# Two successive input LayerNorms on one set of statistics, in a two-layer retention kernel

### What does this kernel compute?

```python
def _layernorm(x, axis=-1, eps=1e-05):
    m = jnp.mean(x, axis=axis, keepdims=True)
    v = jnp.var(x, axis=axis, keepdims=True)
    return (x - m) / jnp.sqrt(v + eps)

xn = _layernorm(x)
# attention stack on X = xn, for each of 2 layers:
Xn = layernorm(X, ln1_w[i], ln1_b[i])           # rsqrt(var + 1e-5) * w + b
Q, K, V = Xn @ WQ[i], Xn @ WK[i], Xn @ WV[i]    # 8 heads of 16
Q, K = rotate(Q), rotate(K)
Yh = ((Q @ K.T) * decay_mask) @ V
G = silu(Xn @ WG[i])
Y = G * groupnorm(Yh) @ WO[i] + X
X = silu(layernorm(Y, ln2_w[i], ln2_b[i]) @ ffn_w1[i] + ffn_b1[i]) @ ffn_w2[i] + ffn_b2[i] + Y
# beside it, from xn: h = silu(xn @ wg.T) * (xn @ wu.T); side = h @ wd.T
out = x + X + side
```

### Which lines change?

With mean m and variance v of a row of x, the second norm of the first has mean zero and variance v/(v+e), so that the two together are (x-m) / sqrt(v(1+e) + e*e). GpSimd now makes both roots, of v+e and of v(1+e)+e*e, from one set of statistics in three operations (`input_roots`), and `ln1_norm` of layer 0 reads `xall` directly. `lin[0]` is still made for the residual and for the side FFN, later in VectorE's list. `input_plus_bias`, which overwrites `xall`, waits for both normalisations. TensorE multiplies zeros (`warm_up`) ahead of the vector transpose, and once behind it. The masks move to SyncE's queue. The calls of all four engines and the assignment of PSUM buffers are in a new order.

```diff
-UNITS = [(0, 0), (0, 1), (0, 2), (0, 3), (1, 0), (0, 4), (1, 1), (0, 5), (1, 2), (0, 6), (1, 3), (0, 7), (1, 4), (1, 5), (1, 6), (1, 7)]
+UNITS = [(0, 0), (0, 1), (0, 2), (0, 3), (1, 0), (0, 4), (1, 1), (0, 5), (0, 6), (1, 2), (0, 7), (1, 3), (1, 4), (1, 5), (1, 6), (1, 7)]
...
             sp.dma_start(rows_of(xall, 0), rows_of(x_v, 0)).then_inc(ld_x[0], 16)
+            sp.dma_start(msk[:, :], masks).then_inc(ld_msk, 16)
...
-            act.dma_start(msk[:, :], masks).then_inc(ld_msk, 16)
...
             nc.scalar.activation(act_warm[:, :], half[:, 0:1], ACT.Silu)
+            x_affine(0)
             side_input(0)
-            x_affine(0)
-            side_weight_out(0)
             x_affine(1)
+            gate(0)
             values(0)
...
+            nc.gpsimd.memset(grow[:, :, 0:1], 1.0)
+            nc.gpsimd.memset(grow[:, :, 1:2], 1.0 + EPS)
+            nc.gpsimd.memset(eps0[:, :, 0:1], EPS)
+            nc.gpsimd.memset(eps0[:, :, 1:2], EPS * EPS).then_inc(half_ready, 1)
...
+            def input_roots(j):
+                need(ln_mv[0], j + 1)
+                nc.gpsimd.tensor_tensor(vv[:, j, :, :], mv[0][:, j, :, 1:2].broadcast_to([P, T, 2]), grow[:, :, :],
+                                        ALU.mult).then_inc(ln_grown, 1)
+                need(ln_grown, j + 1)
+                nc.gpsimd.tensor_tensor(ve0[:, j, :, :], vv[:, j, :, :], eps0[:, :, :], ALU.add).then_inc(ln_eps[0], 1)
+                need(ln_eps[0], j + 1)
+                nc.gpsimd.tensor_tensor(rs0[:, j, :, :], ve0[:, j, :, :], half[:, 0:2 * T].rearrange("p (t a) -> p t a", a=2),
+                                        ALU.pow).then_inc(ln_rstd[0], 1)
...
             def input_plus_bias(j):
                 need(ln_done[0], j + 1)
+                need(ln_done[1], unit_of(0, j) + 1)
...
-            ln_root(0, 0)
-            ln_root(1, 0)
-            ln_root(0, 1)
-            ln_root(1, 1)
-            ln_root(0, 2)
+            input_roots(0)
+            input_roots(1)
             rotate_sum(0)
...
             def ln1_norm(u):
                 s, j = UNITS[u]
                 need(x_turned, u - BUF + 1)
-                ln_normalise(1, u, nrm[u % BUF], rows_of(lin[s], j))
+                need(ln_rstd[s], j + 1)
+                if s == 0:
+                    ln_normalise(1, nrm[u % BUF], rows_of(xall, j), mv[0][:, j, :, :], rs0[:, j, :, 1:2])
+                else:
+                    ln_normalise(1, nrm[u % BUF], rows_of(lin[1], j), mv[1][:, j, :, :], rs[1][:, j, :].unsqueeze(2))
...
+            nc.vector.memset(pe_warm[:, :], 0.0).then_inc(warm_ready, 1)
             input_stats(0)
+            ln1_norm(0)
             input_norm(0)
-            ln1_stats(0)
+            vec_out()
             input_stats(1)
-            ln1_norm(0)
             centre_values(0)
-            input_norm(1)
-            vec_out()
-            ln1_stats(1)
-            input_stats(2)
-            side_weight_scale(0)
-            side_weight_scale(1)
             ln1_norm(1)
             rotate_cos(0)
             rotate_sin(0)
...
+            def warm_up(times):
+                need(warm_ready, 1)
+                for _ in range(times):
+                    mm(SC[:, 3, 0:P], pe_warm[:, :], pe_warm[:, :], start=True, stop=True)
...
+            warm_up(11)
+            vec_turn()
+            warm_up(1)
+            x_turn(0)
+            pe.wait_ge(vec_ready, 1)
+            project_gate(0)
+            pe.wait_ge(xT_ready, 1)
             side_turn(0)
-            vec_turn()
-            x_turn(0)
             project(0, 0)
             project(0, 1)
-            pe.wait_ge(vec_ready, 1)
-            side_weight_turn(0)
             x_turn(1)
-            pe.wait_ge(xT_ready, 1)
-            side_turn(1)
-            pe.wait_ge(sw_ready, 1)
-            side_weight_turn(1)
             project(1, 0)
             project(1, 1)
-            pe.wait_ge(snT_ready, 2)
+            pe.wait_ge(g_ready, 1)
             qk_turn(0)
...
```

More of the change, by code:

```diff
@@ L351, in _ @@
[L351 to L354, removed]
+            side_input(1)
+            gate(1)
+            scores_copy(0)
+            qk_evacuate(1)
+            x_affine(2)
+            scores_copy(1)
+            side_weight_out(0)
+            y_square(0)
+            side_weight_out(1)
+            x_affine(3)
+            y_square(1)
+            side_silu(0, 0)
+            values(2)
             side_silu(0, 1)
-            y_square(1)
@@ L357, in _ @@
-            x_affine(3)
-            values(2)
-            side_silu(0, 2)
             qk_evacuate(2)
             values(3)
-            side_silu(1, 0)
+            side_silu(0, 2)
+            gate(2)
+            scores_copy(2)
+            gate(3)
             y_affine(0)
+            qk_evacuate(3)
             ffn_silu(0, 0)
-            side_silu(1, 1)
             ffn_silu(0, 1)
[L367 to L371, removed]
@@ L372, in _ @@
             scores_copy(3)
             y_square(2)
+            y_affine(1)
+            side_input(2)
+            y_square(3)
             x_affine(4)
+            x_affine(5)
             ffn_silu(1, 0)
-            x_affine(5)
+            side_weight_out(2)
             values(4)
-            y_square(3)
             ffn_silu(1, 1)
             qk_evacuate(4)
+            gate(4)
             values(5)
-            gate(4)
+            y_affine(2)
             scores_copy(4)
             qk_evacuate(5)
+            ffn_silu(2, 0)
@@ L404, in _ @@
[L404 to L407, removed]
+            ffn_silu(2, 1)
+            x_affine(7)
+            x_affine(8)
+            values(6)
+            y_affine(3)
+            side_silu(1, 0)
+            qk_evacuate(6)
+            ffn_silu(3, 0)
+            values(7)
+            y_square(5)
+            values(8)
+            ffn_silu(3, 1)
+            scores_copy(6)
+            qk_evacuate(7)
+            qk_evacuate(8)
+            side_silu(1, 1)
@@ L408, in _ @@
+            scores_copy(7)
+            gate(6)
+            y_square(6)
+            x_affine(9)
+            side_silu(1, 2)
+            gate(7)
+            y_square(7)
             y_affine(4)
-            x_affine(8)
+            x_affine(10)
+            scores_copy(8)
+            gate(8)
             ffn_silu(4, 0)
             ffn_silu(4, 1)
-            side_silu(2, 1)
[L413 to L417, removed]
@@ L418, in _ @@
-            side_silu(2, 2)
[L419 to L424, removed]
-            side_input(4)
[L426 to L433, removed]
+            side_silu(2, 0)
+            values(9)
+            x_affine(11)
+            qk_evacuate(9)
@@ new lines, in _ @@
+            y_affine(5)
+            y_square(8)
+            ffn_silu(5, 0)
+            ffn_silu(5, 1)
+            y_affine(6)
+            ffn_silu(6, 0)
+            scores_copy(9)
+            y_affine(7)
+            ffn_silu(6, 1)
+            ffn_silu(7, 0)
+            qk_evacuate(10)
+            values(10)
+            y_square(9)
+            gate(9)
+            ffn_silu(7, 1)
+            scores_copy(10)
+            y_affine(8)
+            side_silu(2, 1)
+            x_affine(12)
@@ L434, in _ @@
+            side_silu(2, 2)
+            values(11)
+            ffn_silu(8, 0)
+            y_square(10)
+            gate(10)
+            qk_evacuate(11)
+            gate(11)
+            ffn_silu(8, 1)
+            x_affine(13)
+            side_input(3)
+            values(12)
+            gate(12)
+            scores_copy(11)
+            side_input(4)
+            qk_evacuate(12)
+            y_affine(9)
             side_silu(3, 0)
-            x_affine(11)
-            gate(9)
-            y_affine(7)
@@ L451, in _ @@
             side_silu(4, 0)
[L452 to L461, removed]
+            y_affine(10)
+            ffn_silu(10, 0)
+            values(13)
+            ffn_silu(10, 1)
+            values(14)
+            qk_evacuate(13)
             side_input(5)
             side_silu(4, 1)
-            gate(12)
@@ L465, in _ @@
-            values(12)
-            y_affine(10)
+            y_affine(11)
+            qk_evacuate(14)
             side_silu(4, 2)
[L468 to L478, removed]
+            scores_copy(13)
             ffn_silu(11, 0)
             ffn_silu(11, 1)
-            qk_evacuate(14)
@@ L498, in _ @@
-            y_affine(13)
-            side_silu(6, 0)
-            scores_copy(15)
+            y_affine(12)
+            y_square(14)
+            gate(14)
+            values(15)
+            side_silu(5, 2)
+            qk_evacuate(15)
+            side_silu(6, 0)
+            ffn_silu(12, 0)
+            scores_copy(15)
+            y_affine(13)
+            ffn_silu(12, 1)
+            y_square(15)
+            ffn_silu(13, 0)
+            ffn_silu(13, 1)
+            gate(15)
+            side_silu(6, 1)
@@ new lines, in _ @@
+            residual_plus_bias(6)
+            rotate_sum(10)
+            residual_plus_bias(7)
```

(279 more changed lines are left out.)

1025 lines of the change are left out of this document (393 added, 632 removed).

### What does the profiler show before the change?

One profiled execution on the slowest core, in us unless ns is written; L12 is line 12 of the kernel. 1 busy time (PEld: TensorE's weight loads), 2 busy tenths in 40 slices (PEclk: granted clock), 3 DMA queues, 4 the chain that ended last, 5 costly groups with the idle time before them and its releaser, 6 DMA issues.

```text
span 207.6 us, 5571 instructions
## 1 busy us (share of the span) xinstructions
PE 191.1 (92%) x2074; PEld 158.9 (77%) x2074; DVE 161.4 (78%) x498; ACT 99.1 (48%) x261; POOL 142.0 (68%) x164
## 2 busy tenths in 40 slices
PE   0378798999999999989999999999999999999994
PEld 0155675787887789788888888978778986989994
DVE  1679999999999998997698957869953898683530
ACT  1216445385546564625563476243777046263340
POOL 3535589889969997886976498498444867846500
PEclk9999999999999999999999999999999999999999
DMA  6995000000000000001000000000000000000010
GB/s 104 299 254 153 2 3 0 3 2 3 5 2 3 0 3 0 3 0 30 0 3 27 0 3 0 3 25 5 0 0 3 18 12 5 0 25 3 2 52 27
DMA packets 14195, 5.62 MB, mean 27 GB/s; under 512 B 6724, under 2 KB 13656, under 8 KB 14168
## 3 DMA queue, kind: packets, MB, share of 16 engines
q1 hardware_dynamic: 10760, 4.80, 8.7%
q10 hardware_dynamic: 3408, 0.46, 1.6%
HBM read 4.21 MB, written 1.05 MB: 25 GB/s over the span
## 4 chain that ended last, share of the span: by engine, by line
PE 66%; DVE 21%; POOL 6%; issue 3%; DMA 2%; ACT 1%; DVEq 0%; POOLq 0%
PE X L1269 11%; PE X L1259 10%; PE SC L1187 7%; PE SC L1217 6%; PE X L1231 6%; PE X L1294 5%; PE X L1285 4%; PE X L1286 4%; DVE sc L753 3%; DVE nrm L700 3%; PE X L1196 3%; PE X L1243 3%; DVE rsin L737 2%; DVE lin L700 2%; POOL rs L533 2%
## 5 line engine op out<-in xcount | busy, mean ns | idle before, releaser
L545 POOL TENSOR_TENSOR grs<-gsum,half 128x16 f32<-128x16 f32 x16 | 46.6, 2913 | 6.9 <-DVE gsum L767 6.9
L316 ACT ACTIVATE hT<-X,vcol 128x256 f32<-128x256 f32 x64 | 26.7, 472 | 14.9 <-PE X L1259 14.6
L1259 PE MATMUL X<-y2T,w 128*128 128x256 f32 x128 | 33.2, 388 | 0.0
L1269 PE MATMUL X<-w,hT 128*128 128x128 f32 x256 | 32.6, 276 | 0.0
L753 DVE TENSOR_TENSOR sc<-SC,msk 128x512 f32<-128x512 f32 x48 | 31.3, 680 | 1.6 <-PE SC L1217 1.5
L1269 PEld LDWEIGHTS X<-w,hT 128*128 128x128 f32 x256 | 30.7, 192 | 0.9
L533 POOL TENSOR_TENSOR rs<-ve,half 128x2 f32<-128x2 f32 x40 | 28.7, 716 | 3.1
L568 POOL TENSOR_TENSOR sc<-scraw,msk 128x512 f32<-128x512 f32 x16 | 20.8, 1298 | 11.9 <-ACT scraw L293 11.9
L539 POOL TENSOR_TENSOR qk<-rcos,rsin 128x512 f32<-128x512 f32 x16 | 20.6, 1287 | 11.2 <-DVE rsin L737 11.0
L1187 PE MATMUL SC<-wqkv,xT 128*128 128x384 f32 x64 | 25.1, 517 | 1.2 <-ACT xT L261 1.2
L1259 PEld LDWEIGHTS X<-y2T,w 128*128 128x128 f32 x128 | 22.5, 190 | 4.8 <-issue 0.8
(11 more groups left out here) (69 smaller groups left out, 362.1 us busy)
## 6 DMA issues: line engine op xcount, KB each, us to landing
w<-in_L_attn_ffn_w SPq DMA_DIRECT2D x4, 256.0 KB, 4.5
out<-xall SPq DMA_DIRECT2D x8, 128.0 KB, 1.8
xall<-in_L_attn_X SPq DMA_DIRECT2D x4, 128.0 KB, 4.4
rot<-in_rotation SPq DMA_DIRECT2D x2, 256.0 KB, 4.5
xall<-in_L_attn_X SPq DMA_DIRECT2D x1, 512.0 KB, 6.2
msk<-in_masks ACTq DMA_DIRECT2D x1, 193.0 KB, 3.3
qint<-in_L_ffn_w_gate SPq DMA_DIRECT2D x1, 192.0 KB, 5.2
qint<-in_L_ffn_w_up SPq DMA_DIRECT2D x1, 192.0 KB, 5.3
```

The costliest lines, as they stand in the source:

```text
L316: h = nc.scalar.activation(hT[u % BUF][:, f, :], X[FFN_IN[k][u]][:, r * S:(r + 1) * S], ACT.Silu, bias=col(B1 + s * NF + f))
L545: nc.gpsimd.tensor_tensor(grs[u % BUF][:, :], gsum[u % BUF][:, :], half[:, :], ALU.pow).then_inc(grstd_ready, 1)
L1259: m = mm(X[FFN_IN[k][u]][:, r * S:(r + 1) * S], w1[s][:, f * P:(f + 1) * P], y2T[u % BUF][:, :], start=True, stop=True)
L1269: m = mm(X[FFN_OUT[u]][:, t * P:(t + 1) * P], hT[u % BUF][:, f, t * P:(t + 1) * P], w2[s][:, f, :], start=first and (t, f) == (0, 2 * k), ...
```

### How fast was the old version?

| | before |
|---|---|
| time, median of 3 runs | 209.46 us (209.34 to 209.48) |
| profiled execution: time / span | 209.35 / 207.6 us |
| TensorE matmul busy | 191.1 us (92%) |
| VectorE busy | 161.4 us (78%) |
| GpSimd busy | 142.0 us (68%) |
| ScalarE busy | 99.1 us (48%) |
| chain of waits, by engine | PE 66%, DVE 21%, POOL 6%, issue 3%, DMA 2%, ACT 1% |

### Did it help?

The kernel now needs 1.6% less time.

| | before | changed |
|---|---|---|
| time, median of 4 runs | 209.45 us (209.34 to 209.48) | 206.13 us (204.64 to 207.70) |
| profiled execution: time / span | 209.35 / 207.6 us | 204.64 / 202.8 us |
| TensorE matmul busy | 191.1 us (92%) | 192.1 us (95%), 4.7 of it the zeros |
| VectorE busy | 161.4 us | 157.2 us |
| GpSimd busy | 142.0 us | 139.0 us |

The ratio is 0.984, interval 0.982 to 0.987: 1.6% faster. The four executions of the kernel before lie within 0.14 us of each other, those of the changed kernel 3 us apart: 204.64, 206.03, 206.23 and 207.70 us, at mean granted clocks of 0.999, 0.991, 0.992 and 0.975. The profile is that of the fastest, so its span shows more gain than the median.

The account below looks back on a forecast made before the run. TensorE was taken to bound the kernel, busy 191.14 of 207.60 us. A first projection ending 3.2 to 3.5 us sooner, less 0.3 to 0.5, gave about 3.1 us: 206.3 us, range 204.5 to 208.4.

Parts of the forecast that it names:

- the side: Whole kernel: faster at a chance of 0.87, within 0.2% at 0.05, slower at 0.08.
- the earlier start: Ahead of the first projection: one round of statistics in place of two, projection at about 9.7 instead of 11.52, 1.8 us.
- some 0.4 for the new order: Before the first rotation is turned: gate moved up, side weights back, TensorE has less to fill the time; 0.3 to 0.5 off.
- the warm clock: TensorE's start: zeros raise its lower clock, giving back 1.4 us of the first projection and 0.3 of the x transposes.
- the terms as listed: First normalisation: handing over 0.1 us, multiply 0.2, epsilon 0.3, root 1.0, normalising 0.60, after the aggregate at 5.29; end near 7.6.
- the forecast path: To the first projection: value-weight centring, behind the next rows' statistics, holds it to about 9.7 instead of 11.52.
- as a danger: Mask and vector loads, behind one another on one queue, land late; 4 us new idle, about 210.4 us; slower 0.08.
- only a risk: The full stretch: the new order of all engines opens waits; 4 us new idle, about 210.4 us; slower 0.08.

### Why was the prediction right, and where its steps failed?

The main cause of the measured 3.3 us (209.45 to 206.13) is an earlier start of TensorE's work that the order behind it can use. A kernel of the old order with only the new head (closed form for all batches, masks on SyncE's queue, first x and vectors ahead) and one centring call moved back took 207.44 us: 2.1 us. The rest of the new order brings 0.9 (206.53, the changed kernel without its zeros), the zeros 0.4 in the median, which is within the noise. How the 2.1 divides between the closed form and the masks' place was not measured. The time of 206.3 and the side were right, but partly by luck, as errors on both sides cancelled. Forecast were 1.8 us for the earlier start, less some 0.4 for the new order, and 1.7 for the warm clock. Measured were 3.0 us without any zeros, and 0.4 for the zeros.

1. *TensorE bounds the kernel, and only its idle and its slow start can give time.* Right. It was busy 158.30 of the 160 us between 30 and 190 us before and 158.55 after; the lead is made ahead of 30 us.

2. *The first projection waits for two rounds of statistics; with one, only the centring of the value weights holds it, and it starts 1.8 us sooner, near 9.7 us.* The length of the rounds was right: from the first rows to the normalised x the kernel before took 5.03 us, the changed one 3.14, which is the 1.9 us that was forecast. The root took 1.02 us against an assumed 1.0 (the terms as listed end at 7.5 us, not at 7.6). What failed is the path from there to the projection. The closed form alone, in the old order, left the first projection at 11.58 us and made the kernel 0.57 us slower (210.08). What released the projection before was ScalarE's affine operation on the turned x, and what released that was the copy of the vectors on VectorE, which stood behind the second batch's normalisation and ended at 10.88 us. The chain of waits of the kernel before has it:

```profile
10.27 0.52 DVE lin L700 x2
10.78 0.10 DVE vcol L839
...
10.90 0.57 ACT xT L261
```

Only with the copy moved up does the closed form come to bear. In the changed kernel without zeros, two rounds for the first batch alone cost 2.7 us (209.25): the first projection starts 1.7 us later, and the second, now at the lower clock, takes 1.4 us longer. With one round that kernel starts the first projection at 9.73 us, as forecast, but not on the forecast path: the centring ends at 8.53, and TensorE waits for the vectors until 6.67 and is busy from 8.32 to the projection with the gate and the side rows. That the number was met is luck.

3. *The masks' new place counted as nothing, or as a danger.* This step failed. Their move to SyncE's queue let the first rows land at 3.21 instead of 4.51 us; with the masks back on ScalarE's queue the first statistics started at 4.64. The Trainium skill says, in "DMA: Bandwidth & Descriptors" under "Issuing engines are not separate DMA queues", that transfers started by several engines run on the same DMA engines and interleave; the 1.3 to 1.4 us here agree. Only 0.6 us of it reached the first x transpose, because TensorE waited for the vectors until 6.75 us, and with the masks back until 6.78. So the vectors did not land late for the masks, as was feared. At like mean clocks the masks' place is worth an estimated 0.7 to 1.0 us.

4. *Warm TensorE gives back 1.4 us of the projection and 0.3 of the transposes.* The size was right where the clock held: 2.92 to 1.46 us, and 1.9 us between the run without zeros and the fastest with them. That it holds was the mis-step. Executions of the changed kernel spread from 204.64 to 207.70 at clocks of 0.999 down to 0.975, so that the median keeps 0.4. In the trace with the masks on ScalarE's queue the granted clock falls to 0.50, the lower level, near 8 us, where TensorE had been mostly idle since 5.4, and stays there until 18. The Trainium skill's "TensorE: Matmul & The Clock Gate" puts it, under "What's actually happening", that the default state is throttled and activity releases it; this trace agrees, since the clock was at its upper level behind the zeros and at its lower one behind the idle stretch. Such a stretch need not cost the clock: the changed kernel's fastest execution had one about as idle and kept it. With both gaps filled with zeros all four executions were at 0.999 or 1.000, and the median was 205.29. For the slower executions of the changed kernel itself only the mean clock is known, not the place of the fall.

5. *The new order of the engines' lists was only a risk.* This failed too. The new head in the old order took 210.49 us although the first projection started at 9.06, because VectorE then stood 1.57 us at the centring of the second layer's value weights until their load landed. With that one call moved back the time was 207.44; the same move without the head did nothing (209.62). Before, VectorE came to it at 17.90 us, when the weights were there, and the trace showed no wait:

```profile
17.90 0.25 DVE L830 TENSOR_REDUCE vmean<-wqkv 128x8 f32<-128x128 f32 x1
```

Nor is VectorE's smaller work simply off the path between 30 and 190 us. In the old order the missing operations let a normalisation and a GpSimd product start together, and TensorE waited 0.85 us for it with the closed form alone and 1.05 us with the new head and the moved call. The new order has no such wait. That the 0.9 us which it brings is this wait was not tested.

### What carries over to other kernels?

When a step ahead of the critical engine is shortened, look at what else its consumer waits for and where that stands on the lists: here a copy of vectors behind the second batch and a centring behind a load each swallowed the whole gain. The copy stood in the chain of waits before; the centring showed no wait until the head was shorter. If idle TensorE is warmed with zeros, fill the gap up to the first useful product, or the clock that was raised may be lost again and the time then varies from run to run.

### What did the runs show of the hardware?

The granted clock can read 1.00 while TensorE runs at the lower level from the start: before, the first projection took 2.92 us at a reading of 1.00, the second, of the same form, 1.56. That the first ran at the lower level is worked out from other rows: with the masks on ScalarE's queue the same two projections took 2.77 and 2.93 us at a reading of 0.50, and behind the zeros the first took 1.46. Only falls after a rise showed in the reading (0.50 from 8 to 18 us).

With the closed form alone in the old order a VectorE normalisation of 0.59 us took 1.67 beside a GpSimd product of 1.27 us, and left TensorE waiting for 0.85. The Trainium skill's "SBUF — State Buffer" calls the port pair that the two engines share an exclusive lock, under "SBUF: two separate sides"; the trace agrees, as the normalisation grew by 1.08 us. Taking work away can move two such operations onto each other, and so cost time.

GpSimd's power took 0.71 us on 128x2, 1.02 on 128x4 and 2.91 on 128x16 elements, so that the second root beside the first costs 0.3 us, not another 0.7.
